# Batch 1's query and key parts placed ahead of the slot reload, the first scores among the value projections, and a last group in five banks

## The diff under test

The table of tasks is rearranged in three places. Batch 1's query and key projections, the splitting and the placing of their parts come up to three rounds earlier, ahead of the third group's maxima and of the slot reload in SyncE's queue. The first two scores of group 0 and their row maxima stand ahead of the last two value projections, in place of four matmuls whose output nobody reads (`WARM_LAST`), and ScalarE splits the keys' middle part before it normalises batch 2. In the last group the second pass has its own order of rounds (`S2_LAST`) and uses the first pass's three banks as well; the last two exponential tiles get their mask from a matmul of minus 1e30 onto the scores, so GpSimd has none there; the last weighing is of key block 2 alone, with the others placed in earlier rounds, and the output projections of batches 0 to 2 come after it.

```diff
+    S2_LAST = ((0, 1, 2, 3, 4), (5, 7), (6, 8), (9,), ())
...
-    WARM_FIRST, WARM_SECOND, WARM_THIRD, WARM_TURN, WARM_LAST = 9, 1, 3, 6, 4
+    WARM_FIRST, WARM_SECOND, WARM_THIRD, WARM_TURN = 9, 1, 3, 6
     S1_BANKS, S2_BANKS = 3, 2
+    WIDE = K - 1
+    WIDE_BANKS = S1_BANKS + S2_BANKS
...
-    place("qk", (1, 0), 1, 0)
-    place("qk", (1, 1), 1, 2)
+    place("qk", (1, 0), 0, 4)
+    place("qk", (1, 1), 1, 0)
+    place("qk_low", 1, 1, 0)
+    place("place", 1, 1, 1)
     place("slots_load", 0, 1, 3)
-    place("qk_low", 1, 1, 3)
-    place("place", 1, 1, 4)
...
+    for kb, turn in ((0, 0), (1, 0), (3, 0), (2, 1)):
+        place("weigh", (K - 2, kb), K - 1, turn)
+    place("copy_o", K - 2, K - 1, 1)
+    place("oT", K - 2, K - 1, 2)
+    for kb, stage, turn in ((0, K - 1, 3), (1, K - 1, 4), (3, K - 1, 4), (2, K, 0)):
+        place("weigh", (K - 1, kb), stage, turn)
+    place("copy_o", K - 1, K, 0)
...
-    for b in range(B):
-        place("gate", b, K - 2, 1 + b)
+    for b, (stage, turn) in enumerate(((K - 2, 1), (K - 2, 3), (K - 1, 0), (K - 1, 2))):
+        place("gate", b, stage, turn)
     place("silu", 0, K, 0)
-    for b in range(B - 1):
-        place("attT", b, K - 2 + b // 2, 4 if b % 2 else 1)
-        place("proj", b, K - 2 + (b + 1) // 2, 1 if b % 2 else 4)
-        place("finish", b, K, 1)
+    for b, (stage, turn) in enumerate(((K - 2, 1), (K - 2, 4), (K - 1, 1))):
+        place("attT", b, stage, turn)
+    place("proj", 0, K, 0)
+    place("finish", 0, K, 0)
+    place("oT", K - 1, K, 0)
+    for b in range(1, B - 1):
+        place("proj", b, K, 0)
+        place("finish", b, K, 0)
...
+        def scores_bank(n):
+
+            if n < WIDE * S2N:
+                return s2_bank[n % S2_BANKS]
+            return (s2_bank + s1_bank)[(n - WIDE * S2N) % WIDE_BANKS]
+
+        def pe_masks(k, i):
+
+            return k == K - 1 and i >= 2 * G
...
             split_mid(0, 0)
+            split_mid(0, 1)
             normalise_middle()
-            split_mid(0, 1)
...
             turn_x(3)
+            for i in range(len(S1_ROUNDS[0])):
+                scores_by_query(0, i)
             project_v(4)
             project_v(5)
-            keep_clock(WARM_LAST, s1_bank[0])
...
-                if n >= S2_BANKS:
+                since = n - WIDE * S2N
+                if S2_BANKS <= since < WIDE_BANKS:
+                    pe.wait_ge(s1_free, K * S1N)
+                elif since >= WIDE_BANKS:
+                    pe.wait_ge(s2_free, n - WIDE_BANKS + 1)
+                elif n >= S2_BANKS:
                     pe.wait_ge(s2_free, n - S2_BANKS + 1)
-                pt = s2_bank[n % S2_BANKS]
+                pt = scores_bank(n)
...
+                if pe_masks(k, i):
+                    diag = pt[:, :].rearrange("p (c w) -> p c w", c=GP)[:, :, 0:P]
+                    mm = nc.tensor.matmul(diag, maskneg, identb[:, :].rearrange("p (o q) -> p o q", o=1)
+                                          .to_broadcast([P, GP, P]), start=False, stop=True, skip_group_check=True)
                 mm.then_inc(s2_full, 1)
...
-            for i in (1, 3, 5):
-                copy_values(dve, i)
+            copy_values(dve, 1)
+            copy_values(dve, 3)
+            dve.wait_ge(consts_ready, 1)
+            for i in range(len(S1_ROUNDS[0])):
+                row_maxima(0, i)
+            copy_values(dve, 5)
```

More of the change, by code:

```diff
@@ L112, in attention_moe_block @@
     for k in range(K):
-        place("weigh", (k, 0), k + 1, 0)
-        for kb in ((1, 2, 3) if k < K - 1 else (1, 3, 2)):
-            place("weigh", (k, kb), k + 1, 2 if k < K - 1 else 0)
+        if k < K - 2:
+            place("weigh", (k, 0), k + 1, 0)
+            for kb in (1, 2, 3):
+                place("weigh", (k, kb), k + 1, 2)
         place("maxT", k, k - 1, 2)
-        place("copy_o", k, k + 1, 3 if k < K - 1 else 0)
-        place("oT", k, k + 1, 4 if k < K - 1 else 0)
+        if k < K - 2:
+            place("copy_o", k, k + 1, 3)
+            place("oT", k, k + 1, 4)
+    for kb, turn in ((0, 0), (1, 0), (3, 0), (2, 1)):
[5 more added lines that the diff above has]
+    place("copy_o", K - 1, K, 0)
     ffn = [(2, 2), (2, 3), (2, 4)]
@@ L144, in stage_order @@
         for turn in range(ROUNDS):
-            second = [("s2", k * S2N + S2_ITEMS.index(i)) for i in S2_ROUNDS[turn]] if 0 <= k < K else []
+            second = [("s2", k * S2N + S2_ITEMS.index(i)) for i in (S2_LAST if k == K - 1 else S2_ROUNDS)[turn]] if 0 <= k < K else []
             ahead, r = divmod(k * ROUNDS + turn + LEAD, ROUNDS)
             first = [("s1", (ahead, S1_ITEMS.index(i))) for i in S1_ROUNDS[r]] if 0 <= ahead < K else []
+            if ahead == 0 and r == 0:
+                first = []
             for n in range(max(len(first), len(second))):
@@ L561, in mask_probs @@
                 for n, first, apart in ((G, 0, QT), (2 * G, G * QT, QT), (2 * G, G * QT + 3, QT), (S2N, 2 * G * QT, 2)):
-                    if n == bank + 1:
+                    if n == bank + 1 and not pe_masks(k, n - 1):
                         pool.wait_ge(s2_free, k * S2N + n)
@@ L668, in exponential @@
                 act.wait_ge(s2_full, n + 1)
-                nc.scalar.activation(probs[:, k % 2, S2_ITEMS[at], :], s2_bank[n % S2_BANKS][:, :], ACT.Exp,
+                nc.scalar.activation(probs[:, k % 2, S2_ITEMS[at], :], scores_bank(n)[:, :], ACT.Exp,
                                      scale=SCALE).then_inc(s2_free, 1)
@@ L734, in project_qk, with scores_by_query @@
                 nc.tensor.matmul(m[:, :], w, xnT[b], start=True, stop=True).then_inc(full(f"{'qk'[i]}{b}"), 1)
+            def scores_by_query(k, i):
+                b, g = divmod(k, NG)
+                n = k * S1N + i
+                if i == 0 and g == 0:
+                    pe.wait_ge(parts_placed[b], PLACED)
+                if n >= S1_BANKS:
+                    pe.wait_ge(s1_free, n - S1_BANKS + 1)
+                pt = s1_bank[n % S1_BANKS]
+                half, blocks, qt = S1_ITEMS[i]
+                w = (qt + 1) * P
+                rows = rows_of(half)
+                for j in blocks:
+                    mm = nc.tensor.matmul(pt[:, j * w:(j + 1) * w] if len(blocks) > 1 else pt[:, 0:w],
+                                          stack[rows, b, g * GP + j, 0, qt * P:(qt + 1) * P],
+                                          stack[rows, b, g * GP + j, 1, 0:w], start=(j == blocks[0]),
+                                          stop=(len(blocks) == 1), skip_group_check=True)
+                if len(blocks) == 1:
+                    mm.then_inc(s1_full, 1)
             pe.wait_ge(consts_ready, 1)
@@ L793, in count_ahead @@
                 mm.then_inc(full("route"), 1)
[L795 to L813, removed]
             def cover_future(k, i):
@@ L845, in scores_by_key @@
                     mm = nc.tensor.matmul(pt[:, at:at + w], stack[rows, b, g * GP + j, 1, kb * P:(kb + 1) * P],
-                                          stack[rows, b, g * GP + j, 0, kb * P:S], start=True, stop=True,
+                                          stack[rows, b, g * GP + j, 0, kb * P:S],
+                                          start=(at == 0 or not pe_masks(k, i)), stop=not pe_masks(k, i),
                                           skip_group_check=True)
+                if pe_masks(k, i):
+                    diag = pt[:, :].rearrange("p (c w) -> p c w", c=GP)[:, :, 0:P]
+                    mm = nc.tensor.matmul(diag, maskneg, identb[:, :].rearrange("p (o q) -> p o q", o=1)
+                                          .to_broadcast([P, GP, P]), start=False, stop=True, skip_group_check=True)
                 mm.then_inc(s2_full, 1)
@@ L862, in weigh_values @@
                 b, g = divmod(k, NG)
-                final = QT - 2 if k == K - 1 else QT - 1
+                final = QT - 2 if k >= K - 2 else QT - 1
                 pe.wait_ge(s2_free, k * S2N + (G, 2 * G, S2N, 2 * G)[kb])
-                pe.wait_ge(masked, 4 * k + (1, 2, 4, 3)[kb])
+                if not (kb == 2 and k == K - 1):
+                    pe.wait_ge(masked, 4 * k + (1, 2, 4, 3)[kb])
                 if kb == 0:
@@ L942, in project_attn @@
                     m = s1_bank[b]
-                    pe.wait_ge(s1_free, K * S1N)
+                    pe.wait_ge(s2_free, K * S2N)
                 else:
@@ L1060, in normalise_x, with row_maxima @@
                 ins.then_inc(xn_ready[b], 1)
+            def row_maxima(k, i):
+                n = k * S1N + i
+                dve.wait_ge(s1_full, n + 1)
+                half, blocks, qt = S1_ITEMS[i]
+                w = (qt + 1) * P
+                if len(blocks) == 1:
+                    bank, j = s1_bank[n % S1_BANKS][:, 0:w], blocks[0]
+                    nc.vector.tensor_tensor_reduce(bank, bank, causal[:, S - w:S], 1.0, NEG, ALU.add, ALU.max,
+                                                   mx[:, k % 2, half, j, qt:qt + 1]).then_inc(s1_free, 1)
+                    return
```

(4 more changed lines are left out.)

## The program it belongs to

```python
xn = _layernorm(x, axis=-1)
# attention
qk = xn @ qk_w + qk_b
q, k = jnp.split(qk, 2, axis=-1)
v = xn @ v_w
...
scores = jnp.einsum('bhqd,bhkd->bhqk', q, k) / jnp.sqrt(jnp.float32(hd))
attn = jax.nn.softmax(jnp.where(causal, scores, neg), axis=-1)
new_attn = resid_gain * attn + skip_gain * eye[None, None] - centre_gain * uniform[None, None]
out = jnp.einsum('bhqk,bhkd->bhqd', new_attn, v)
s = out.transpose(0, 2, 1, 3).reshape(b, s, d) @ cproj_w
# feed-forward: one expert for each token, C = int(1.25 * T / E) places for each expert
expert_idx = jnp.argmax(softmax(tokens @ gate_w.T), axis=-1)
...
h = jax.nn.relu(jnp.einsum('ecd,edh->ech', dispatch, w1))
expert_out = jnp.einsum('ech,ehd->ecd', h, w2)
ans = jnp.einsum('tec,ecd->td', combine_weights, expert_out)
g = silu(ans)
x = x + s * g
```

## Baseline

| what | value |
|---|---|
| time, median of 3 runs | 258.68 us (257.13 to 262.36) |
| time of the profiled execution | 257.47 us |
| its span in the trace | 255.7 us |
| PE (TensorE) busy | 212.4 us (83%) |
| DVE (VectorE) busy | 187.9 us (73%) |
| ACT (ScalarE) busy | 141.0 us (55%) |
| POOL (GpSimd) busy | 109.6 us (43%) |
| chain that ended last, by engine | PE 59%, DVE 21%, ACT 6%, DMA 6%, SyncE's queue 4% |

### Its profile

How to read it: one execution, slowest core, us unless ns; L and a number is a source line. 1 busy time by engine, 2 the same in 40 slices (tenths; PEclk the granted TensorE clock), 3 DMA queues, 4 the chain that set the end, 5 groups by cost and what they waited for, 6 DMA issues and landing times.

```text
span 255.7 us, 4878 instructions
## 1 busy us (share of the span) xinstructions
PE 212.4 (83%) x1702; PEld 115.8 (45%) x1702; DVE 187.9 (73%) x581; ACT 141.0 (55%) x276; POOL 109.6 (43%) x153
## 2 busy tenths in 40 slices
PE   5875795997708998999899898999898988898862
PEld 1453331233204745465557455656465433434431
DVE  6976988867712686868876778788767998994353
ACT  4564005556603766764756585747465756667740
POOL 7041377863920507521342123302511278688314
PEclk9999569579756999999999999999999999999995
DMA  6779211101970320793124223970300111111005
GB/s 173 242 171 275 60 52 52 44 12 39 259 157 3 84 81 6 194 244 100 50 64 125 65 79 99 241 198 7 123 4 0 46 31 35 34 31 36 10 3 164
DMA packets 28587, 23.60 MB, mean 92 GB/s; under 512 B 2337, under 2 KB 25458, under 8 KB 28530
## 3 DMA queue, kind: packets, MB, share of 16 engines
q1 hardware_dynamic: 27504, 21.20, 31.7%
q0 software_dynamic: 1024, 2.07, 2.8%
q10 hardware_dynamic: 34, 0.01, 0.0%
HBM read 13.40 MB, written 4.72 MB: 71 GB/s over the span
## 4 chain that ended last, share of the span: by engine, by line
PE 59%; DVE 21%; ACT 6%; DMA 6%; SPq 4%; issue 3%; DVEq 0%; ACTq 0%
PE o_bank L872 13%; PE s_bank L845 9%; PE mi_bank L927 7%; PE mi_bank L917 7%; DVE s_bank L1167 6%; PE s_bank L808 5%; PE mi_bank L734 3%; DMA stack<-parts 3%; PE s_bank L822 3%; DVE mx L1171 2%; ACT probs L669 2%; SPq L431 2%; PE mi_bank L763 2%; PE mi_bank L890 2%; PE mi_bank L901 2%
## 5 line engine op out<-in xcount | busy, mean ns | idle before, releaser
L669 ACT ACTIVATE probs<-s_bank 128x512 f32<-128x512 f32 x160 | 86.5, 593 | 46.6 <-PE s_bank L845 46.6
L1167 DVE CUSTOM_DVE_ANT_0 s_bank<-s_bank,causal 128x512 f32<-128x512 f32 (+1 forms) x128 | 77.9, 644 | 30.4 <-PE s_bank L808 30.0
L565 POOL TENSOR_SCALAR_AFFINE_SELECT probs<-probs 128x512 f32<-128x512 f32 x64 | 40.0, 638 | 100.8 <-ACT probs L669 100.5
L808 PE MATMUL s_bank<-stack 64*128 64x512 bf16 (+3 forms) x256 | 55.8, 320 | 12.0 <-DMA stack<-parts 8.0
L845 PE MATMUL s_bank<-stack 64*128 64x128 bf16 (+3 forms) x256 | 49.7, 309 | 4.5 <-DMA stack<-mx_rows 1.9
L872 PE MATMUL o_bank<-probs,v_aug 128*9 128x256 f32 (+3 forms) x512 | 42.8, 455 | 0.0
L1171 DVE TENSOR_REDUCE mx<-s_bank 128x2 f32<-128x256 f32 (+1 forms) x64 | 32.7, 553 | 1.1 <-PE s_bank L822 1.0
L845 PEld LDWEIGHTS s_bank<-stack 64*128 64x128 bf16 x256 | 15.1, 95 | 35.0 <-ACT probs L669 18.1
L808 PEld LDWEIGHTS s_bank<-stack 64*128 64x128 bf16 x256 | 19.7, 96 | 24.6 <-DVE mx L1167 9.1
L917 PE MATMUL mi_bank<-slot_xT,w_sb 128*128 128x160 f32 x128 | 22.3, 309 | 4.9 <-DVE onorm L1200 3.7
L700 ACT ACTIVATE mx_rows<-mi_bank 12x512 bf16<-12x512 bf16 x16 | 9.4, 587 | 28.3 <-PE mi_bank L901 28.3
(11 more groups left out here) (135 smaller groups left out, 253.8 us busy)
## 6 DMA issues: line engine op xcount, KB each, us to landing
w_sb<-in_L_ffn_w SPq DMA_DIRECT2D x32, 256.0 KB, 3.2
stack<-parts SPq DMA_DIRECT2D x24, 256.0 KB, 5.1
slot_sb<-slot_rows SPq DMA_DIRECT2D x5, 256.0 KB, 6.3
result_rows<-slot_sb SPq DMA_DIRECT2D x5, 256.0 KB, 2.3
x_sb<-in_L_attn_x SPq DMA_DIRECT2D x4, 256.0 KB, 4.3
out<-w_sb SPq DMA_DIRECT2D x3, 256.0 KB, 2.3
stack<-mx_rows SPq DMA_DIRECT2D x32, 6.0 KB
slot_rows<-in_L_attn_x SPq DMA_DIRECT2D x1, 256.0 KB, 6.9
```

The source lines that it names most:

```text
L565: nc.gpsimd.affine_select(out=v, in_=v, compare_op=ALU.is_ge, fill=0.0, base=0, pattern=[[0, G], [1, P]], channel_multiplier=-1).then_inc( ...
L669: nc.scalar.activation(probs[:, k % 2, S2_ITEMS[at], :], s2_bank[n % S2_BANKS][:, :], ACT.Exp, scale=SCALE).then_inc(s2_free, 1)
L808: mm = nc.tensor.matmul(pt[:, j * w:(j + 1) * w] if len(blocks) > 1 else pt[:, 0:w], stack[rows, b, g * GP + j, 0, qt * P:(qt + 1) * P], s ...
L1167: nc.vector.tensor_tensor_reduce(bank, bank, causal[:, S - w:S], 1.0, NEG, ALU.add, ALU.max, mx[:, k % 2, half, j, qt:qt + 1]).then_inc(s1 ...
```

## On the chip

The edit saved 5.4% of the run time.

The changed kernel takes 244.54 us (median of 5 runs, 244.45 to 252.93), the kernel before 258.09 us. The ratio is 0.9463, with a 95% interval of 0.9402 to 0.9523: about 13.5 us faster. In a second series on another occasion it took 246.22 us (median of 6, 244.60 to 249.08) against 257.61 us, ratio 0.9486 (0.9431 to 0.9541).

What follows compares the result with a forecast made beforehand. The prediction took the kernel to be held first by a DMA, batch 1's parts behind the slot reload. Terms 8 + 1 + 0.5 + 2.7 = 12.2 us, taken as 11 us off 258.7 us, gave 247.7 us, range 243.5 to 253.0 us.

Steps and rivals of the forecast that it cites:

- First term: Wait for batch 1's parts behind the slot reload: placing them earlier saves about 8 us, plus about 1 us of clock.
- the second size: Weighing behind the idle time: 24 matmuls took 2.27 us at a lowered clock, 1.41 us later; about 1 us more gained.
- The 1.2 us that the forecast took off its sum: Whole kernel: of 12.2 us only 11 us counted, since part of the hole may return as waits for reloaded slots.
- Second term: Start: two row maxima move into VectorE's wait for value projections, unless batch 0's parts land late; 0.5 us gained.
- two row maxima leave the chain: Start: row maxima of 0.61 and 0.59 us no longer stand on the chain between the routing steps; counted as 0.5 us.
- Third term: End: shorter last weighing, a moved projection and closer exponentials, less VectorE's gating of batch 0; 2.7 us gained.
- a last weighing of a quarter of its matmuls: End: the last weighing of 2.31 us shrinks to a quarter of its matmuls, 1.7 us gained.
- the projection of 0.89 us that the forecast counted: End: the projection ahead of the last weighing moves behind it, 0.9 us gained.
- The term for exponentials closer together: End: five banks and no GpSimd mask on the last tiles let exponentials run closer together, about 0.8 us by estimate.
- The gating of batch 0: End: VectorE's gating, now ahead of the last normalisation, gives back about 0.7 us.
- The strongest way to the other side: Batch 1: busy GpSimd makes low parts late, SyncE's queue holds maxima and reload, the hole only moves; about 260 us.

## Review

### Why the prediction was right, and where it missed

The prediction was 247.7 us, with a range of 243.5 to 253.0 us, and the kernel took 244.54 us in the first series and 246.22 us in the second. The direction, the main cause and the range held. Of its three terms, all three sizes were off, and in different directions, so that the number came near in part by luck.

**The main cause is the order in SyncE's queue.** In the kernel before, the six transfers of batch 1's query and key parts were issued behind the slot reload, and all engines stood still until they had landed: TensorE for 7.96 us. With only the table's lines of these parts moved ahead of the reload, the kernel took 245.78 us against 257.61 us: 11.8 us, where the whole change gave 11.4 us in the same series (12.4 us for both without the highest run of either). With the reload issued first again and all the rest of the change kept, the early projections and splitting too, it took 258.46 us beside 257.02 us, no better than before the change. The Trainium skill, page "DMA: Bandwidth & Descriptors", section "Queues, rings and completion order", says that each DMA engine takes the descriptors of one issuer's row in ring order; the trace of that last kernel agrees as far as it shows the parts' issues at 67.07 us and later directly behind the reload's, and the last of them landing 6.47 us after its issue.

**First term: 8 us of idle time and 1 us of clock; measured 11.8 us.** The mechanism was right and the second size too small. The 1.2 us that the forecast took off its sum, for waits for the reloaded slots, did not come: the first such wait went from 0.50 us to 0.71 us. The idle time was read correctly (7.96 us). But the forecast priced the half clock by one group of 24 matmuls behind the idle time. With the parts moved alone, the first expert's matmuls began 12.2 us earlier: 8.0 us of idle time, 0.9 us won before the slots' first turning, and 3.3 us in the work around it, where a group of eight weighing matmuls fell from 1.90 to 1.05 us, the 24 from 2.35 to 1.48 us and the turning of a slot tile from 1.12 to 0.66 us. In 60 to 80 us the granted clock rose from 0.83 and 0.55 to 1.00 and 1.00, full speed of 2.4 GHz instead of stretches at 1.2 GHz. The Trainium skill, page "TensorE: Matmul & The Clock Gate", section "HAM oscillation — how this bites in real kernels", describes this pattern, a wait for a DMA behind which the next work runs throttled; the trace of the kernel before agrees behind the idle time, where the 24 matmuls take 2.27 us against 1.41 us later. The group of eight, however, ran at half clock ahead of the idle time, and what had lowered the clock there stays open.

**Second term: the start gains 0.5 us; measured a loss of about 2 to 4 us.** The step that failed was that two row maxima leave the chain. They stayed on it, ahead of the last copy of values instead of between two steps of the routing. The forecast said that late parts of batch 0 could spoil it, but didn't check when they land: TensorE waited 1.70 us for them, with the last two value projections behind, and the routing ended 2.5 us later than before the change (its last step began at 30.48 us instead of 28.00 us). With the new start left out and the rest of the change kept, the kernel took 242.27 us against 246.22 us for the whole change in the same series (and 244.54 us for it in the first one). Yet this wait isn't the reason either, or not alone: with the first scores put back behind the projections and the rest of the start kept, it took 247.72 us. What this kernel shows is a granted clock at half in 28 to 36, 48 to 52 and 64 to 70 us. The forecast counted the four unread matmuls that the change removes as nothing, and they are missing here. But the kernel before, that with the parts moved alone and that with the end changed alone have all four, idle for 2.2 us at that place and are at 0.50 in 28 to 36 us too. Only the kernel of 242.27 us, with the same old start, stays at 1.00 up to 32 us. So the runs don't show that the missing matmuls lower the clock, and what makes up the loss beyond the later routing stays open.

**Third term: the end gains 2.7 us; measured 4.3 us alone (253.32 us), for partly other reasons.** The forecast took 1.7 us from a last weighing of a quarter of its matmuls. It still has 32 matmuls and takes 2.27 us, because the last score stands ahead of the first of the last group's weighings in TensorE's order, so all four key blocks follow it without a break. So the 1.7 us did not come, and that the end is worth more than forecast all the same is luck. What did pay is ahead of the last weighing: three groups of exponentials (3.1 us) are off the chain, and with the projection of 0.89 us that the forecast counted two more, of 0.89 us and 1.09 us, have moved behind it. With the end alone changed, the last weighing ended at 241.42 us instead of 244.86 us, 3.4 us earlier, and from there to the end it was 10.7 us instead of 10.8 us. The term for exponentials closer together, by five banks and no GpSimd mask, was 0.8 us by estimate and the one that should have been larger; which of the two does it was not separated from the moved projections. The gating of batch 0 takes 0.69 us in the changed kernel, but it costs less than the forecast's 0.7 us: the last normalisation's first step begins 1.82 us behind the last weighing instead of 1.53 us, as it had to wait for a turning on TensorE in any case. Its second step costs another 1.0 us that the forecast didn't have (below).

**The strongest way to the other side** was that GpSimd makes the low parts of batch 1 late, SyncE's queue holds the maxima and the reload behind them, and the idle time only moves. With the parts moved alone GpSimd did the low parts in 54.55 to 56.82 us, and the last transfer was issued at 57.4 us, ahead of the third group's maxima at 59.32 us. The queue was done with the parts at 58.29 us, so the idle time stayed away, with about 1 us to spare ahead of the maxima.

The errors cancelled: 9 for 11.8 us, 0.5 for a loss of 2 to 4 us, 2.7 for 4.3 us. The change without its start was the fastest version measured, at 242.27 us.

### What to carry to other kernels

When every engine stands still behind one DMA, look at what the issuing queue had to do just before it, and count beside the idle time the matmuls around it that run at half clock: here most of 3.3 us beside 8.0 us. Before work is moved ahead in an engine's fixed order, look up when its inputs land, as whatever stands behind it waits too. Before a chunk of work is counted as shorter, write down the order in which the engine will meet it. Before a lower clock in one profile is put down to an edit, look whether kernels without the edit show it too.

### What the runs showed of the hardware

A busy TensorE can run at half clock for long: in the kernel that has the whole change except that the first scores stand behind the value projections, the window of 34 to 36 us is busy for 2.00 us of 2 at a granted clock of 0.50, and so is 66 to 68 us. The whole change shows that clock and time move together from run to run of one kernel: of six runs, those of 244.60, 244.62 and 245.22 us had mean granted clocks of 0.955, 0.956 and 0.957, and those of 247.22 and 247.64 us 0.944 and 0.948.

A tiny VectorE operation can wait for a GpSimd one. In the changed kernel the multiplication of 128x16 elements in the last normalisation takes 1.18 us instead of 0.18 us. VectorE's timeline of the profiled execution of 247.22 us, and GpSimd's under it:

```profile
236.83 1.18 DVE L1241 TENSOR_TENSOR recg<-rec,gains 128x16 f32<-128x16 f32 x1
```

```profile
236.72 1.27 POOL L600 TENSOR_TENSOR w_sb<-w_sb,x_sb 128x512 f32<-128x512 f32 x1 [3.49 <-DVE w_sb L1279]
```

It ends when GpSimd's addition ends, 238.01 against 237.99 us. The addition is batch 0's, which the change has moved ahead of the normalisation. The Trainium skill, page "SBUF — State Buffer", section "🔬 SBUF: two separate sides", says that a VectorE operation with two SBUF inputs is blocked for the whole of a GpSimd operation that reads SBUF and started first; the two ends agree with it.
